# 33 filler matmuls in place of 79 on TensorE in a two-layer decoder kernel

## The diff under test

The string of turns of TensorE loses 46 of its 79 letters. Runs of fillers are cut to half of their length or less, and seven single ones go. No `0` or `1` moves, so the order of real steps is the same, and the other engines' strings are not touched.

```diff
@@ TURNS
     "pe":
-        "00000100111001100011000011bb0111101100100dd01dd110dd01dddd01dd1dddddddddddddddd1dd01dd00100000h00000"
-        "00010011011110011001111101111111110d1ddd00d1d0101hhh0h101cccccc10010ggggg000110ee010fff0111a01bb1bbb"
-        "1bb01c0001000ff0ff10111011011ddd10dd100001000000010011111011111111101000001001001101010111111",
+        "00000100111001100011000011b0111101100100d01d110d01dd01d1dddddddd1d01d0010000000000000100110111100110"
+        "011111011111111101d0010101h0101ccc10010gg000110e010f011101b1b1b010001000f0f10111011011d10d1000010000"
+        "00010011111011111111101000001001001101010111111",
```

## What the kernel has to compute

```python
x = _layernorm(x + _L0_attn_ref(x, ...))       # Mamba-like state space block
x = _layernorm(x + _L0_xattn_ref(x, ctx, mask, ...))   # cross attention, one head
x = _layernorm(x + _L0_ffn_ref(x, ...))        # 8 experts, each takes its top 32 tokens
x = _layernorm(x + _L1_attn_ref(x, ...))       # linear attention, elu + 1, 16 heads
x = _layernorm(x + _L1_xattn_ref(x, ctx, ctx, ...))    # softmax attention, 16 heads of 8
x = _layernorm(x + _L1_ffn_ref(x, ...))        # 6 experts, top 2 per token
```

## Where the time went without the edit

| | |
|---|---|
| time, 3 runs | 157.39, 159.86, 160.52 us, median 159.86 us |
| profiled execution: its own time | 157.21 us |
| span of the slowest core (all cores) | 155.1 us (153.5 to 155.1) |
| granted clock, mean of each core | 0.990 to 1.000 |
| filler matmuls | 79, from 29.4 to 124.5 us |

### One profiled run, no edit

How to read it: one execution, slowest core, us unless ns; L and a number is a source line. 1 busy time by engine, 2 the same in 40 slices (tenths; PEclk the granted TensorE clock), 3 DMA queues, 4 the chain that set the end, 5 groups by cost and what they waited for, 6 DMA issues and landing times.

```text
span 154.0 us, 3177 instructions; the slowest of 8 cores (153.5 to 155.1 us)
## 1 busy us (share of the span) xinstructions
PE 136.0 (88%) x1219; PEld 96.0 (62%) x1219; DVE 93.8 (61%) x336; ACT 68.1 (44%) x155; POOL 34.0 (22%) x56
## 2 busy tenths in 40 slices
PE   0079999998889999999998999999999999999960
PEld 0068977745454375677775655956445688979960
DVE  2347067886748978933344796598932564534793
ACT  3016799646140054122427404435479757644200
POOL 0405706465610100059011310600000101000011
PEclk9999999999999999999999999999999999999995
DMA  5889999980447000000000000000000000000002
GB/s 126 213 220 361 321 328 293 345 306 19 132 127 150 0 4 0 6 2 0 4 4 0 0 0 0 0 4 0 9 4 4 0 0 2 4 0 0 0 0 68
DMA packets 5046, 11.77 MB, mean 76 GB/s; under 512 B 546, under 2 KB 3560, under 8 KB 4648
## 3 DMA queue, kind: packets, MB, share of 16 engines
q1 hardware_dynamic: 5032, 11.59, 25.3%
HBM read 10.50 MB, written 1.05 MB: 75 GB/s over the span
## 4 chain that ended last, share of the span: by engine, by line
PE 65%; DVE 17%; DMA 4%; issue 4%; ACT 4%; POOL 3%; SPq 1%; POOLq 0%; DVEq 0%; ACTq 0%
PE bank L840 7%; DVE sm L900 6%; PE bank L859 6%; PE bank L465 5%; PE bank L647 5%; PE bank L420 4%; DMA w_mamba<-in_w_mamba 4%; PE bank L427 4%; PE bank L618 4%; PE bank L432 3%; PE bank L630 3%; PE bank L792 2%; PE bank L445 2%; PE bank L502 2%; PE bank L438 2%
## 5 line engine op out<-in xcount | busy, mean ns | idle before, releaser
L1524 POOL TENSOR_TENSOR sm<-mv,neg_half 128x2 f32<-128x2 f32 x12 | 8.5, 708 | 77.5 <-DVE mv L908 77.5
L420 PE MATMUL bank<-w_shapes 128*128 128x512 bf16 x79 | 21.9, 380 | 0.0
L1488 ACT ACTIVATE HF<-bank,w_shapes 128x256 f32<-128x256 f32 x24 | 10.0, 472 | 8.8 <-PE bank L859 5.8
L1340 ACT ACTIVATE A<-bank 128x256 f32<-128x256 f32 (+1 forms) x14 | 5.3, 382 | 16.2 <-PE bank L427 4.8
L840 PE MATMUL bank<-T,w_mixture 128*128 128x256 f32 x48 | 12.3, 385 | 0.0
L900 DVE TENSOR_REDUCE sm<-bank 128x4 f32<-128x512 f32 (+2 forms) x20 | 11.0, 600 | 1.5 <-PE bank L438 0.9
L859 PEld LDWEIGHTS bank<-w_mixture,HF 128*128 128x128 f32 x96 | 11.6, 192 | 0.3
L859 PE MATMUL bank<-w_mixture,HF 128*128 128x128 f32 x96 | 11.6, 276 | 0.0
L924 DVE TENSOR_SCALAR X<-R,mv,sm 128x128 f32<-128x128 f32 x24 | 7.8, 368 | 4.5 <-POOL sm L1524 4.4
L420 PEld LDWEIGHTS bank<-w_shapes 128*128 128x128 bf16 x79 | 7.4, 102 | 5.0 <-issue 0.6
L1590 POOL TENSOR_SCALAR HF<-w_shapes,sm 128x128 f32<-128x128 f32 x8 | 6.2, 792 | 15.2 <-DVE sm L1152 15.2
(11 more groups left out here) (222 smaller groups left out, 277.1 us busy)
## 6 DMA issues: line engine op xcount, KB each, us to landing
w_choice<-in_w_choice SPq DMA_DIRECT2D x1, 2064.0 KB, 14.8
w_choice_down<-in_w_choice_down SPq DMA_DIRECT2D x1, 2048.0 KB, 20.6
w_mixture<-in_w_mixture SPq DMA_DIRECT2D x1, 1552.0 KB, 25.5
KS<-k_parts SPq DMA_DIRECT2D x4, 192.0 KB, 4.0
w_select<-in_w_select SPq DMA_DIRECT2D x1, 672.0 KB, 21.9
w_conv<-in_w_conv SPq DMA_DIRECT2D x1, 512.0 KB, 7.5
k_parts<-KPART SPq DMA_DIRECT2D x4, 128.0 KB, 2.1
w_mamba<-in_w_mamba SPq DMA_DIRECT2D x1, 400.0 KB, 6.4
```

Of the source, the lines that this page charges most:

```text
L420: mm(bank[g][k][:], dense[:, 0:P], dense, start=True, stop=True)
L1340: act.activation(dst(g), bank[g][k][0:rows, 0:cols], ACT.Identity if bias is not None else ACT.Copy, scale=scale, **kw).then_inc(sig(step, ...
L1488: act.activation(HFW[g][:, e % 4, f * W:(f + 1) * W], bank[g][e % 2][:, f * W:(f + 1) * W], ACT.Gelu, bias=piece["b1"][:, FT1 * e + f:FT1 ...
L1524: pool.tensor_tensor(sm[6][g][:, 0:GB], mv[g][:, :, 1], neg_half[:], ALU.pow)\
```

## A guess before measuring

It took the chain of waits between TensorE and other engines as the bound: 1.3 us plus some 2.7 us, at most 4.0, about half kept, so 2 us less gives 157.2 us, range 153.8 to 162.5, with the clock expected to hold.

## Timing with the edit

Run time went up by 2.8%.

| | before | after |
|---|---|---|
| time | 159.69 us (156.93 to 160.52) | 161.81 us (161.11 to 162.64) |
| ratio to before | | 1.0284, 95% interval 1.0221 to 1.0347 |
| profiled execution: its own time, span of the slowest core | 157.21, 155.1 us | 162.78, 161.0 us |

What follows compares the result with a forecast made beforehand.

Steps and rivals of the forecast that it cites:

- It held for some 4.8 us without work: Behind the last real matmul, ending at 148.1 us: clock held some 4.8 us idle; longest hole left open about 1.7 us.
- Slower through the clock: Thinned stretches between 45 and 117 us: clock falls to 1.2 GHz, making it 164 us; slower by over 2%: 0.22.
- 2 us won on the chain of waits: Gaps between 29 and 125 us: at most 4.0 us can be won on the chain, about half kept: 2 us.
- eleven or so shorter ones: Short gaps counted on the chain besides those of six and five: lose 0.2 to 0.5 us each, some 2.7 us.
- 9.9 us of TensorE's time leave, most of them off the chain: 46 fillers removed at 0.216 us each, 9.9 us; most lies where another engine is awaited.

## Review

### Why the prediction was wrong

It forecast 157.2 us, 2 us less than before, and said that the clock would hold; the kernel took 161.81 us, with a ratio to before of 1.0284 (1.0221 to 1.0347). 161.81 us lies within its range of 153.8 to 162.5 us, but the change was the other way. The main cause is the clock: behind the hole of 1.8 us left open at about 52 us it falls from 2.4 to 1.2 GHz on some cores, and the expert matmuls there run at 1.2 GHz. Opening this one hole in the kernel before, with the 71 other fillers kept, gave a ratio of 1.0191 (1.0126 to 1.0255). Putting the 18 fillers of the stretch around it back into the changed kernel gave 1.0003 (0.9970 to 1.0035).

- **"It held for some 4.8 us without work", so holes of 1.7 us are safe: the step that failed.** The prediction took the time for which the clock held behind the last matmul as the length of hole that it stands. The size of the hole was right (1.82 us), but neither the 4.8 us nor what was drawn from them. They were counted from 148.1 us, which is where the chain of waits leaves TensorE for VectorE, and not the end of the last matmul. On the same core (core 2) that end is at 143.02 + 6.93 = 149.95 us, and the clock fell at about 152.9 us, 2.9 us later:

```profile
143.02 6.93 PE L859 MATMUL bank<-w_mixture,HF 128*128 128x128 f32 x60
```

  Other cores of the same trace held it for 2.0 to 5.2 us. Core 1 is the shortest. Its last matmul ends at 148.94 us, and its windows show the mean clock at 0.73 between 150 and 152 us, which is 1.1 us at the lower level, so it fell at about 150.9 us:

```profile
150.00:152.00 2.00, 0.00 (x0) 0.00 (x0) 1.42 (x7) 0.00 (x0) 0.69 (x1) 0.73 0.15 43
152.00:154.00 2.00, 0.00 (x0) 0.00 (x0) 0.00 (x0) 0.00 (x0) 0.00 (x0) 0.50 0.31 88
```

  Read rightly, the tail would still have called a hole of 1.8 us safe. What failed is the inference itself, that a hole shorter than the tail's hold keeps the clock. In the kernel before with only this hole opened, the clock fell on four of eight cores, 0.4 to 2.3 us after TensorE had resumed work. In the changed kernel with this hole filled, it fell on four cores although TensorE had not been idle for longer than 0.56 us at a stretch in the 10 us before. So the longest hole alone does not tell whether the clock holds; what does is not settled by these runs.

- **Slower through the clock, named as the strongest other way, at 164 us and a chance of 22%.** It happened, at a smaller size. In the profiled execution after the change, four cores of eight took 11.86 to 12.87 us in place of 8.84 for the stretch behind the hole, 3 to 4 us more. The later falls, in the softmax attention and on all eight cores, made the stretch there (from the first matmul of line 761 to that of line 803) 0.80 to 0.95 us longer on seven of them and 1.84 us on one. What was missed is that a chance per core is near a certainty for the slowest of eight: in that execution four cores were untouched by the first fall, and still it took 162.78 us against 157.21. In every execution of the changed kernel on record, at least one core had a mean clock of 0.948 or less, against 0.990 or more on all cores of the profiled execution before.
- **2 us won on the chain of waits: not there.** The prediction counted the gaps of six fillers (1.29 us) and of five (1.08 us), and eleven or so shorter ones, as on the chain of waits, and half of what leaves them as won. The stretch of the kernel with the six and the five, in the linear attention, took 13.52 to 13.54 us on every core before and 13.52 to 13.53 after. The timeline of the kernel before (core 2) shows why, for the six. The next real matmul, L427 at 93.88 us, waits for the operand that VectorE ends at 93.40 + 0.43 = 93.83 us, while the fillers end at 93.85 us:

```profile
92.82 1.03 PE L420 MATMUL bank<-w_shapes 128*128 128x512 bf16 x4
...
93.40 0.43 DVE L1196 TENSOR_TENSOR A<-bank,sm 128x256 f32<-128x256 f32 x1
...
93.88 0.44 PE L427 MATMUL bank<-w_shapes,A 128*128 128x128 f32 x2
```

  The chain names the last to end, by 0.02 us, and nothing of the second in line. In the kernel after, the same wait stands in the open with VectorE's name (core 2, timeline):

```profile
92.24 0.81 PE L420 MATMUL bank<-w_shapes 128*128 128x512 bf16 x3
93.73 0.44 PE L427 MATMUL bank<-w_shapes,A 128*128 128x128 f32 x2 [0.68 <-DVE A L1196]
```

  What the thinning did win is small and in the softmax attention: with the clock up, the stretch from line 761 to line 803 took 9.95 us thinned against 10.03 before, and from line 803 to line 840 8.25 against 8.38, together 0.2 us. Ahead of the experts, where 16 of 32 fillers left, the matmuls from line 479 to line 585 took 35.03 to 35.07 us before and 35.03 to 35.05 after.
- **9.9 us of TensorE's time leave, most of them off the chain: right.** The fillers' busy time went from 21.9 to 11.0 us, and in the stretches compared it shortened nothing but the 0.2 us above.

How much of the loss belongs to the hole and how much to the other thinned gaps is settled only in part; each makes the clock fall without the other. With the hole full and all else thin the ratio was 1.0087 (1.0051 to 1.0124); the interval of the hole alone (1.0126 to 1.0255) and that of the whole change (1.0221 to 1.0347) overlap, and the hole alone was measured in four executions only, on another chip than the kernels with fillers put back. With only the 14 fillers between 80 and 98 us left out, nothing was lost: the ratio was 0.9953 (0.9916 to 0.9989), the clock stood at 1.00 until the last matmul, and where the half per cent comes from stays open.

### What to carry to other kernels

A filler matmul that stands on the chain of waits is a cost only by the time between the end of the operand awaited next and the end of the filler: look up that operand's end before counting a gain, here 0.02 us behind a chain entry of 1.29 us. The end of the chain's last TensorE entry is not the end of TensorE's work (148.11 against 149.95 us here). How long the clock held behind the last matmul is no safe length for a hole in the middle: even the shortest hold of the eight cores, 2.0 us, was longer than the hole of 1.82 us that lost the clock. Measure the thinned kernel itself, one stretch at a time, and look at the clock of all cores. With the slowest of eight cores as the metric, an event that hits each core now and then is paid in nearly every run.

### What was not expected of the hardware

- An open hole of 1.82 us, in a stretch with TensorE busy for 3.67 of 5.5 us, was enough for the clock to fall on four of eight cores, while the others kept it with the same schedule (same edit, core 0: clock 1.00 from 20 to 149 us).
- The clock also fell without such a hole. With the longest gap filled and the others thin, it fell on four of eight cores near 57 us, although TensorE had been busy for 4.67 of the 5 us up to 55 us on one of them.
- Once down, it stayed down through busy TensorE: windows with 4.94 and 5.00 us of work in 5 us stood at 0.50.
- In the kernel after the change, cores 0 and 1 showed a third value from 131 us to the end of their matmuls, with TensorE busy all the time, and took 28.06 and 28.13 us for the last stretch in place of 24.38. Windows of core 0 and, in the second fence, of core 2 of the same execution:

```profile
140.00:150.00 10.00, 10.00 (x68) 9.54 (x67) 4.84 (x16) 2.40 (x6) 0.00 (x0) 0.81 0.01 2
```

```profile
140.00:150.00 10.00, 10.00 (x85) 9.84 (x84) 6.57 (x26) 2.41 (x6) 0.04 (x1) 1.00 0.01 2
```
